# Layer-norm tiles 10 to 15: transposed by TensorE instead of by DMA, in an attention and feed-forward layer

**Profile.** One profiled execution on the slowest core, in us unless ns is written; L12 is line 12 of the kernel. 1 busy time (PEld: TensorE's weight loads), 2 busy tenths in 40 slices (PEclk: granted clock), 3 DMA queues, 4 the chain that ended last, 5 costly groups with the idle time before them and its releaser, 6 DMA issues.

```text
span 1100.0 us, 17312 instructions; the slowest of 8 cores (1095.8 to 1100.0 us)
## 1 busy us (share of the span) xinstructions
PE 1065.0 (97%) x5207; PEld 465.9 (42%) x5312; DVE 788.3 (72%) x1215; ACT 454.4 (41%) x538; POOL 457.1 (42%) x511
## 2 busy tenths in 40 slices
PE   4899999999999999999999999999999999999997
PEld 2444444444444444444444444444444444444443
DVE  3660255548887877888777878787777778887786
ACT  4343321123444444444444444444444444444442
POOL 5120032229444352616262625343443626162564
PEclk9999999999999999999999999999999999999999
DMA  9934024466540505050504042231405050405024
GB/s 192 268 59 77 13 41 61 73 101 107 77 60 18 78 1 77 1 78 1 77 1 77 14 64 32 47 48 30 69 9 78 1 77 1 78 1 77 2 115 192
DMA packets 66871, 67.98 MB, mean 62 GB/s; under 512 B 44000, under 2 KB 44000, under 8 KB 66528
## 3 DMA queue, kind: packets, MB, share of 16 engines
q0 software_dynamic: 21024, 39.86, 23.8%
q1 hardware_dynamic: 45760, 27.01, 10.1%
HBM read 88.08 MB, written 8.39 MB: 88 GB/s over the span
## 4 chain that ended last, share of the span: by engine, by line
PE 93%; DMA 3%; DVE 2%; issue 1%; ACT 1%; POOL 0%; DVEq 0%; ACTq 0%; SPq 0%; POOLq 0%
PE PS L490 70%; PE PS L431 5%; PE PS L416 5%; PE PS L458 5%; PE PS L405 4%; PE PS L482 4%; DMA wv_bf<-wvT 2%; DMA x_t<-x 1%; DVE x_t L648 1%; POOL wv_bf L210 0%; PE PS L391 0%; DVE negmax L710 0%; ACT P_hi L803 0%; PE PS L446 0%; DVE U L648 0%
## 5 line engine op out<-in xcount | busy, mean ns | idle before, releaser
L648 DVE TENSOR_TENSOR x_t<-PS,x_t 128x512 f32<-128x512 f32 x640 | 438.5, 686 | 164.4 <-PE PS L490 162.1
L811 ACT ACTIVATE h<-PS 128x2048 bf16<-128x2048 f32 x128 | 240.3, 1877 | 197.5 <-PE PS L482 197.4
L490 PE MATMUL PS<-T,h 128*128 128x512 bf16 x1017 | 261.9, 380 | 1.1 <-issue 1.0
L297 POOL TENSOR_TENSOR T<-wlo 128x512 bf16<-128x512 bf16 x64 | 71.9, 1152 | 296.5 <-DVE S L682 296.5
L297 POOL TENSOR_TENSOR T<-whi,T 128x512 bf16<-128x512 bf16 x124 | 143.9, 1192 | 57.5 <-DVE S L682 55.3
L787 ACT COPY x_t<-PS 128x512 f32<-128x512 f32 x128 | 74.6, 583 | 186.9 <-PE PS L490 186.9
L490 PEld LDWEIGHTS PS<-T,h 128*128 128x128 bf16 x1024 | 94.9, 98 | 120.7 <-issue 15.6
L490 PE MATMUL PS<-whi,h 128*128 128x512 bf16 x495 | 130.3, 380 | 1.4 <-DVE U L648 0.6
L490 PE MATMUL PS<-whi,S 128*128 128x512 bf16 x500 | 129.6, 379 | 1.0 <-issue 0.3
L490 PE MATMUL PS<-T,S 128*128 128x512 bf16 x501 | 129.8, 379 | 0.7
L490 PE MATMUL PS<-wlo,S 128*128 128x512 bf16 x501 | 129.8, 379 | 0.6
(11 more groups left out here) (78 smaller groups left out, 904.6 us busy)
## 6 DMA issues: line engine op xcount, KB each, us to landing
wlo<-wcT POOLq DMA_DIRECT2D x64, 256.0 KB, 7.3
whi<-wcT POOLq DMA_DIRECT2D x64, 256.0 KB, 11.9
x_t<-x SPq DMA_DIRECT2D x16, 512.0 KB, 15.7
y<-x_t SPq DMA_DIRECT2D x16, 512.0 KB, 3.5
wv_bf<-wvT POOLq DMA_DIRECT2D x8, 256.0 KB, 17.2
wk_bf<-wkT POOLq DMA_DIRECT2D x8, 256.0 KB, 28.0
abA<-abp POOLq DMA_DIRECT2D x1, 1024.0 KB, 10.6
abB<-abp POOLq DMA_DIRECT2D x1, 1024.0 KB, 15.3
```

What stands on the lines that cost most here:

```text
L297: i = e.tensor_tensor(out=out[:, z, :], in0=a[:, z, :], in1=b[:, z, :], op=ALU.subtract)
L490: i = e.matmul(bank(bk), A[:, z, j * 128:(j + 1) * 128], B[:, z, :], start=(first and z == 0), stop=(z == 3), skip_group_check=True)
L648: e.tensor_tensor(out=acc, in0=bank(bk), in1=acc, op=ALU.add).then_inc(v_cpe, 1)
L811: e.activation(out=h[Bk % 2][:, R % 2, :, :, :].rearrange("p z s t -> p z (s t)"), in_=bank(bk, 4).rearrange("p (z k) -> p z k", k=512), f ...
```

**Old kernel.**

- median time: 1100.67 us (lowest 1100.14)
- the profiled execution: 1101.54 us, span 1100.0 us (slowest of 8 cores, 1095.8 to 1100.0 us)
- TensorE matmul busy: 1065.0 us, 97% of the span
- VectorE busy: 788.3 us, 72%
- ScalarE busy: 454.4 us, 41%
- GpSimd busy: 457.1 us, 42%
- DMA queue 1 (hardware): 45760 packets, 27.01 MB, 10.1% of 16 engines
- chain that ended last: PE 93%, DMA 3%, DVE 2%, issue 1%, ACT 1%

**Computes.**

```python
# x: (8, 2048, 1024) float32
def attn(x, W):                      # W: (2048, 1024)
    kv = x @ W.T
    K, V = kv[..., :1024], kv[..., 1024:]
    scores = einsum('bqd,bkd->bqk', x, K) + causal_mask
    return x + einsum('bqk,bkd->bqd', softmax(scores), V)

def ffn(x, rail_maker, rail_up_proj, w_cproj):
    xr = x.reshape(b, t, 64, 16)
    y = einsum('btri,hrij->bthrj', xr, rail_maker)
    z = einsum('bthrj,hrkj->bthrk', y, rail_up_proj)
    return gelu(z.reshape(b, t, 16384)) @ w_cproj.T

x = x + attn(layernorm(x), W)
x = x + ffn(layernorm(x), rail_maker, rail_up_proj, w_cproj)
```

**Change tried.**

`NP` becomes 16: tiles 10 to 15 go the same way as tiles 0 to 9, with eight transposes each on TensorE and a copy of 128x1024 bfloat16 from PSUM by VectorE. The six DMA transposes of `xlroll` and their semaphores are gone, and ScalarE waits for TensorE's transposes where it waited for the DMA. The DMA transposes of the attention probabilities and of the second normalization stay.

```diff
-    d_l1 = [sem("d_l1_%d" % q) for q in range(NT)]
...
-    NP = 10
+    NP = 16
...
-        for q in range(NP, NT):
-            e.wait_ge(a_xl, q + 1)
-            e.dma_start_transpose(out=xl_fm[:, :, q * 128:(q + 1) * 128],
-                                  in_=xlroll[:, q % 4, :]).then_inc(d_l1[q], 16)
...
             if q + 1 < NP:
                 t_norm_transpose(e, q + 1)
-            if q < NP:
-                e.wait_ge(v_lnTe, q + 1)
-            else:
-                e.wait_ge(d_l1[q], 16)
+            e.wait_ge(v_lnTe, q + 1)
             e.wait_ge(v_ve, q - 2)
...
-            if q < NP:
-                v_norm_out(e, q)
+            v_norm_out(e, q)
             v_values_out(e, q - 3)
...
-            if q >= 4 + NP:
-                e.wait_ge(d_l1[q - 4], 16)
-            elif q >= 4:
+            if q >= 4:
                 e.wait_ge(p_lnT, q - 3)
```

**Outcome.** About level: a run takes 0.26% more time than it did.

| | before | after |
|---|---|---|
| median time | 1101.65 us | 1103.48 us (lowest 1103.16) |
| the profiled execution | 1101.54 us, span 1100.0 us | 1103.36 us, span 1101.8 us |
| ratio after to before | | 1.0026, 95% interval 1.0015 to 1.0036 |
| TensorE matmul busy | 1065.0 us | 1072.9 us |
| VectorE busy | 788.3 us | 792.6 us |

The median of before is that over its further executions beside the changed kernel (it was 1100.67 us above). The changed kernel is slower by 0.26%, about 2.9 us. In some executions of most kernels here the cores of half the chip, or all of them, have a lower granted clock and the time is up to 1320 us; the medians count these executions, the ratios leave them out, and so a ratio says more than the difference of two medians.

What follows compares the result with a forecast made beforehand. The prediction took TensorE to bound the changed stage and everything behind it. Six more tiles at 0.45 us of transposes add 2.7 us to 1100.7 us, giving 1103.4 us, range 1101.5 to 1105.5.

Steps and rivals of the forecast that it cites:

- The stage is bound by TensorE, and no value matmul waits for a DMA transpose, so taking these away frees nothing: Values of tiles 9 to 15, about 59 to 84 us: TensorE sets the pace; removing six DMA transposes frees nothing.
- Eight transposes cost 0.45 us beside 3.45 us of value matmuls, six times 0.45 is 2.7 us: TensorE's rounds for six more tiles: each becomes 3.90 us, adding 2.7 us in all on the path.
- VectorE has room for six copies of 0.69 us: VectorE in the added rounds: idles 0.57 us a round with the copy, 2.23 us with value copies alone.
- the new rounds would look like the old ones: Rounds of the six added tiles: like those up to tile 9, where VectorE carries the copy and idles 0.57 us.
- The second ground given: VectorE's later rounds before the change, with value copies alone: 2.23 us idle a round, as room for the 0.69 us copies.
- ScalarE has each tile ready some 1.3 us before its transposes: From tile 10 on: normalized at 58.25 us, transposes starting about 59.55 us, so they needn't wait; following rounds repeat this.
- Nothing behind swallows the 2.7 us: Keys, attention and feed-forward: all start 2.7 us later and are TensorE's too, so the delay reaches the end.
- The loop falls out of step, 1127 us: TensorE, VectorE, ScalarE loop: each added tile waits a further 3.9 us round, 26 us in all; over 2% slower, chance 0.02.

**Why the prediction was right.**

The prediction was 1103.4 us, 2.7 us above the kernel before, in a range of 1101.5 to 1105.5 us; the median is 1103.48 us and the ratio 1.0026. That the median agrees to 0.1 us is luck: the kernel before alone had medians of 1100.67, 1101.65 and 1101.37 us in three sets of executions.

The main cause of the measured outcome is TensorE's own time for the six added groups of eight transposes. They stand on the path that sets the end, and nothing hides them: from TensorE's last wait in the first stage, ahead of tile 5's transposes, to the first key matmul it was 43.67 us before and 46.35 us after, 2.68 us more. With TensorE's transposes alone added to the kernel before, the ratio was 1.0022 (1.0013 to 1.0031) and this stretch 46.35 us. With each of the six groups made three times in the changed kernel the stretch was 51.71 us, 8.04 us more than before, and the ratio 1.0091 (1.0072 to 1.0111); the other 2 us of the 10 us behind this ratio arose after the first key, where TensorE waited for the second norm.

- *The stage is bound by TensorE, and no value matmul waits for a DMA transpose, so taking these away frees nothing.* Right. With the DMA transposes kept in the changed kernel and waited for, the ratio was 1.0025 (1.0016 to 1.0035), the same as without them. A DMA transpose of a tile took 3.1 us from issue to landing in that run and a round of TensorE 3.9 us.
- *Eight transposes cost 0.45 us beside 3.45 us of value matmuls, six times 0.45 is 2.7 us.* Right: the chain after has rounds of 0.45 and 3.45 us, and over the eight cores the keys start 2.4 us later as a median (83.4 against 81.0 us). The whole time resolves the cost only to 0.15% to 0.36%, 1.7 to 4.0 us; the stretch named above gives 2.68 us, the same on every core but one.
- *VectorE has room for six copies of 0.69 us.* Right in the outcome: with the six copies alone added the ratio was 1.0005 (0.9995 to 1.0014). That the new rounds would look like the old ones held too: VectorE idles 0.57 us a round in both. The second ground given, 2.23 us of idle time a round later on, was too simple; it was read from rounds after 70 us. Between 59 and 70 us VectorE ran without a gap at 2.62 us a round, working off value copies of tiles that TensorE had already finished, until it had caught up at 70 us. What made room is that its work fits in TensorE's round: 2.62 us before and 3.19 us with only the copies added are below 3.45 us, and in the changed kernel it is 3.90 - 0.57 = 3.33 us in a round of 3.90 us.
- *ScalarE has each tile ready some 1.3 us before its transposes.* Right, it is 1.5 us: tile 11 is ready at 60.43 us and its transposes start at 61.90 us after, and TensorE's waits for `xlroll` stay at four, all in the first tiles.
- *Nothing behind swallows the 2.7 us.* Right within what can be seen: from the first key matmul to the end the cores take 1016.1 us before and 1016.45 us after, as medians.
- *The loop falls out of step, 1127 us.* It didn't happen: no added group of transposes waited.

The span of the slowest core went up by 1.8 us only. Its core before, core 6, had lost time on its own, 1.63 us between tile 5's transposes and the keys. After 2.73 us of idle time in front of tile 5's transposes its granted clock was 0.84 and 0.82 as means of 35 to 40 and 40 to 45 us, and sixteen value matmuls took 4.67 us in its chain where the other rounds have 3.45 us. Windows of one microsecond show 0.50 from 39 to 41 us, the 1.2 GHz level, and 1.00 again from 42 us:

```profile
35.00:40.00 5.00, 2.27 (x14) 1.23 (x12) 3.85 (x8) 2.78 (x10) 1.20 (x1) 0.84 1.02 256
40.00:45.00 5.00, 5.00 (x26) 2.30 (x25) 3.53 (x6) 2.84 (x9) 1.20 (x1) 0.82 1.04 255
...
39.00:40.00 1.00, 1.00 (x7) 0.53 (x5) 0.10 (x2) 0.65 (x4) 0.54 (x1) 0.50 0.97 268
40.00:41.00 1.00, 1.00 (x4) 0.35 (x3) 1.00 (x2) 0.94 (x3) 0.00 (x0) 0.50 1.19 266
42.00:43.00 1.00, 1.00 (x6) 0.48 (x5) 0.98 (x2) 0.00 (x0) 0.90 (x1) 1.00 1.03 266
```

These are windows of that core (busy us and count of TensorE's matmuls, of its weight loads, of VectorE, ScalarE and GpSimd; then the granted clock, DMA share, GB/s). The idle time alone doesn't settle it: with TensorE's transposes alone added, core 3 idled 2.87 us at the same place and kept 1.00. A difference of a few microseconds is therefore better read from one stage over all cores than from the two profiled spans.

The Trainium skill, "TensorE: Matmul & The Clock Gate", part 4 on the PE-mode transpose, says that a transpose's output goes to PSUM and needs a VectorE copy after it; here it does, with 0.69 us a tile. It puts a 128x128 bfloat16 transpose at about 390 ns in isolation and about 275 ns in one kernel. By the smaller of these, 48 transposes one after the other would be 13 us, an estimate from that page; here the record of one is 219 ns long, but they overlap, and eight in a row took 0.45 us in the chain, 56 ns each, and 24 took 1.34 us, so the measurement decides.

**What to carry to other kernels.**

Where TensorE runs without a gap, as in this stage, work that is moved to it costs its full time in the chain, however short (0.45 us a tile here), and taking work off a queue that nobody waits for returns nothing. Work out the room of a partner engine from its own round with the added instruction against the round of the engine that sets the pace, not from idle time somewhere else in the stage. To see an effect of a quarter of a percent, measure on every core from the last wait ahead of the changed rounds to the start of the next stage: here that gave 2.68 us where the whole time gave 1.7 to 4.0 us. To be sure of the cause, magnify the suspected cost two or three times.

**What the runs showed that was not expected.**

- The same sixteen value matmuls took 3.45 us on most cores and 4.67 us on core 6 of the kernel before, with a granted clock of 0.50 in part of them, after an idle stretch of 2.73 us. With the groups made three times the granted clock of core 1 was likewise 0.84 and 0.81 between 285 and 295 us, about a wait of 3.9 us that ended at 287.9 us.
- The load and the DMA transpose at the start of the feed-forward products are a near second path: `xl_fm<-xlroll` took 6.46 us in the changed kernel, with 0.4 us of waiting by TensorE, and 9.53 us with the groups made three times, with 3.9 us of waiting, on the slowest core of each. In that run six of the eight cores waited there, 0.6 to 3.9 us.
